# One stored row per token for six experts, shares picked in the expert loop, and attention weights moved to the projection

## The edit

A token's stored row becomes 272 values wide: 256 values, the token's number, its six expert numbers, its six shares and padding. All six scatters of a token read the same row, in `xn` itself; `out_rows` and ScalarE's six copies are gone, and `xn` is written again only after the scatters of two groups earlier have landed. In the expert loop VectorE compares the six numbers with this expert's and sums the matching share. The slots of an expert are read with consecutive slots on consecutive partitions (three pieces of 1088 bytes per partition) instead of three consecutive slots per partition. Routing becomes a class that can also be run inside the small mixture, but no caller passes `route`, so this part of the new code is not built. The small mixture's and the projection's loops over groups are unrolled. The scores read `xt`, and the route stage keeps no `xg`. The attention's weight products move from the end of the first route stage into the projection, in three parts beside groups 1 to 3.

```diff
-ROW = D + 4
-AT, SHARE = D, D + 1
+ROW = D + 16
+AT, EXPERTS, SHARES, PAD = D, D + 1, D + 1 + K1, D + 1 + 2 * K1
...
 route stage, ScalarE
-            def copies(g):
-                rows_free(act, g)
-                act.wait_ge(norm.xn_done, g + 1)
-                for j in range(GT):
-                    last = act.copy(out_rows[g % 2][:, j, :, 0:D],
-                                    norm.xn[g % 2][:, j, :].unsqueeze(1).to_broadcast([P, K1, D]))
-                last.then_inc(copies_done, 1)
...
 route stage, VectorE
+    def xn(self, dve, g):
+        free = [] if g < 2 else [(self.norm.turned, g - 1), (self.scattered[g % 2], 16 * GT * K1 * (g // 2))]
+        self.norm.vector_xn(dve, g, free, g % 2)
...
+        dve.tensor_tensor(rows[:, :, SHARES:PAD], self.exped[:, :, :], self.inverse[:, :, :].to_broadcast([P, GT, K1]),
+                          ALU.mult)
+        dve.tensor_copy(rows[:, :, EXPERTS:SHARES], self.expert[:, :, :])
+        s.then(dve.tensor_copy(rows[:, :, AT], self.token[:, GT * g:GT * g + GT]))
...
 route stage, GpSimd
+    def scatter(self, pool, g):
+        pool.wait_ge(self.slots_done, g + 1)
+        pool.sem_inc(self.begun, 1)
+        for j in range(GT):
+            for k in range(K1):
+                at = self.slot_now[g % 2][:, j * K1 + k:j * K1 + k + 1]
+                pool.indirect_dma_start(out=self.core.slots_x, out_offset=bass.IndirectOffsetOnAxis(ap=at, axis=0),
+                                        in_=self.rows[g % 2][:, j, :], in_offset=None, bounds_check=SLOTS - 1,
+                                        oob_is_err=False).then_inc(self.scattered[g % 2], 16)
...
 expert stage
-        x_view = core.slots_x.rearrange("(e p j) d -> p e (j d)", p=P, j=CT)
+        x_view = core.slots_x.rearrange("(e j p) d -> p e j d", p=P, j=CT)
...
-                act.wait_ge(kept, e + 1)
-                act.copy(row[par][:, :], sent[:, at(e), :, 0].rearrange("p a j -> p (a j)"))
+                act.wait_ge(share_done, e + 1)
+                act.copy(row[par][:, :], row_f[:, at(e), :].rearrange("p a j -> p (a j)"))
...
-                dve.tensor_copy(sent[:, at(e), :, :].rearrange("p a j i -> p (a j) i"), x[par][:, :, AT:AT + 2]
-                                ).then_inc(kept, 1)
+                dve.scalar_tensor_tensor(shares[par][:, :, :], x[par][:, :, EXPERTS:SHARES], numbers[:, at(e)],
+                                         x[par][:, :, SHARES:PAD], ALU.is_equal, ALU.mult).then_inc(shares_done, 1)
+                dve.tensor_copy(row_f[:, at(e), :].rearrange("p a j -> p (a j)"), x[par][:, :, AT]).then_inc(kept, 1)
+                dve.wait_ge(shares_done, e + 1)
+                dve.tensor_reduce(share[:, at(e), :].rearrange("p a j -> p (a j)"), shares[par][:, :, :], AX, ALU.add
+                                  ).then_inc(share_done, 1)
                 dve.wait_ge(w_hi_done, e + 1)
...
 projection (g is the group)
+                if g:
+                    absorbed.products(pe, g - 1)
                 pe.wait_ge(chain, CHAIN * g + CHAIN + 1)
...
+                if g:
+                    absorbed.copies(act, g - 1)
...
-            over_groups(dve, group)
+            for g in range(GROUPS):
+                group(g, g == GROUPS - 1)
+            absorbed.vector(dve)
```

More of the change, by code:

```diff
@@ L182, in __init__ @@
         self.rstd = sb("ln_rstd", [P, GT])
-        self.xn = [sb(f"xn{i}", [P, GT, D]) for i in range(buffers)]
-        self.xg = sb("xg", [P, DK, GW])
+        self.xn = [sb(f"xn{i}", [P, GT, width]) for i in range(buffers)]
+        self.xg = sb("xg", [P, DK, GW]) if keep_xg else None
         self.xt = (xt or sb("xt", [P, DK, TOKENS])) if keep_xt else None
@@ L243, in copy @@
                                   bias=self.shift[:, k:k + 1], scale=self.scale[:, k:k + 1])
-        for k in range(DK):
-            last = copy(self.xg[:, k, :], k)
-        last.then_inc(self.xg_done, 1)
+        if self.xg is not None:
+            for k in range(DK):
+                last = copy(self.xg[:, k, :], k)
+            last.then_inc(self.xg_done, 1)
         if self.keep_xt:
@@ L367, in small_moe_stage, with _ @@
         added = sem("added")
+        if route:
+            route = Route(core, ctx, route, sem, B[7], CLEARED)
+        shared = route and route.shared
         block = ctx.enter_context(nc.Block())
+        if route:
+            @block.sync
+            def _(sp):
+                route.sync(sp)
         if first_use:
@@ L409, in gate_up @@
                 if c == 0:
+                    if route and g >= 2:
+                        pe.wait_ge(route.norm.xt_done, g - 1)
                     turn_weights(g)
@@ L434, in group @@
                     if c == 1 and not last_group:
-                        norm.tensor(pe, g + 1, [(score_read, g + 1), (weight_done, g + 1)])
+                        norm.tensor(pe, g + 1, [(score_read, g + 1), (weight_done, g + 1)] +
+                                    ([(route.score_done, g - 1)] if route and g >= 2 else []))
                     if c == 2 and not last_group:
                         scores(g + 1)
+                    if route and g >= 2:
+                        if c == 0:
+                            route.scores(pe, g - 2)
+                        if c == 3:
+                            route.places(pe, g - 2, [(norm.xg_done, min(g + 2, GROUPS))])
+                    if route and g >= 1 and c == 5:
+                        route.norm.tensor(pe, g - 1, [(score_read, min(g + 2, GROUPS))] +
+                                          ([(route.places_read, g - 1), (route.score_done, g - 1)] if g >= 2 else []), (g - 1) % 2)
             norm.tensor(pe, 0)
@@ L446, in _ @@
                 pe.wait_ge(w_lo_done, 2)
-            over_buffered_groups(pe, group)
+            for g in range(GROUPS):
+                group(g, g % 2, None, g == GROUPS - 1)
+            if route:
+                route.scores(pe, GROUPS - 2)
             for j in range(GT):
                 down(GROUPS - 1, 1, j)
+            if route:
+                before, last = GROUPS - 2, GROUPS - 1
+                route.places(pe, before, [])
+                shared.tensor_start(pe)
+                pe.wait_ge(gated, C0 * GROUPS + 2)
+                pe.wait_ge(weighted, C0 * GROUPS + 1)
+                pe.wait_ge(added, TILES + 1)
+                shared.gate_up(pe, 0, 0)
+                shared.gate_up(pe, 0, 1)
+                route.norm.tensor(pe, last, [(route.score_done, last), (route.places_read, last)], last % 2)
+                shared.gate_up(pe, 0, 2)
+                route.scores(pe, last)
+                shared.down(pe, 0)
+                shared.gate_up(pe, 1, 0)
+                shared.gate_up(pe, 1, 1)
+                route.places(pe, last, [(route.norm.xt_done, last + 1)])
+                shared.gate_up(pe, 1, 2)
+                shared.down(pe, 1)
+                for g in range(2, GROUPS):
+                    for c in range(shared.NC):
+                        shared.gate_up(pe, g, c)
+                    shared.down(pe, g)
+                shared.tensor_end(pe)
         @block.scalar
@@ L474, in group @@
                     act.activation(silu[c % 2][:, :], B[2 * (c % 2)][:, :], ACT.Silu).then_inc(silu_done, 1)
+                    if route and g >= 1 and c == 5:
+                        route.norm.scalar_copies(act, g - 1)
                     act.wait_ge(weighted, n + 2)
@@ L480, in group @@
                         split(g + 1, 1 - par)
+                    if route and g >= 2:
+                        if c == 0:
+                            route.copy_scores(act, g - 2)
+                        if c == 2:
+                            route.exp(act, g - 2)
+                    if route and g >= 1 and c == 4:
+                        route.norm.scalar_std(act, g - 1)
             norm.scalar_std(act, 0)
@@ L493, in _ @@
                 act.copy(w_hi[2][:, :], raw[2][:, :]).then_inc(w_hi_done, 1)
-            over_buffered_groups(act, group)
+            for g in range(GROUPS):
+                group(g, g % 2, None, g == GROUPS - 1)
+            if route:
+                before, last = GROUPS - 2, GROUPS - 1
+                route.copy_scores(act, before)
+                route.exp(act, before)
+                route.norm.scalar_std(act, last)
+                shared.scalar(act, 0, 0)
+                shared.scalar(act, 0, 1)
+                route.norm.scalar_copies(act, last)
+                shared.scalar(act, 0, 2)
+                route.copy_scores(act, last)
+                route.exp(act, last)
+                for g in range(1, GROUPS):
+                    for c in range(shared.NC):
+                        shared.scalar(act, g, c)
         @block.gpsimd
@@ L508, in _ @@
             split(0, 0)
-            over_buffered_groups(pool, group)
+            for g in range(GROUPS):
+                group(g, g % 2, None, g == GROUPS - 1)
+            if route:
+                route.scatter_start(pool)
```

(183 more changed lines are left out.)

279 lines of the change are left out of this document (193 added, 86 removed).

## What the kernel has to compute

```python
def _L1_ffn_ref(hidden_states, gate_w, w_gate, w_up, w_down, sh_gate, sh_up, sh_down):
    # E = 64 experts, 6 per token, N = 2048 tokens, F = 176, D = 256
    C = CAP_FACTOR * ((A + E - 1) // E)                  # 384 slots per expert, A = 12288
    scores = jax.nn.softmax(x @ gate_w.T, axis=-1)
    topk_w, topk_idx = jax.lax.top_k(scores, TOP_K)
    topk_w = topk_w / (topk_w.sum(-1, keepdims=True) + 1e-20)
    ...
    buf = jnp.zeros((E, C, D), x.dtype).at[se, pos_c].add(...x[st]...)
    g = jnp.einsum('ecd,efd->ecf', buf, w_gate)
    u = jnp.einsum('ecd,efd->ecf', buf, w_up)
    eo = jnp.einsum('ecf,edf->ecd', jax.nn.silu(g) * u, w_down)
    gathered = eo[se, pos_c] * (sw * valid.astype(sw.dtype))[:, None]
    y = jnp.zeros_like(x).at[st].add(gathered).reshape(B, S, D)
    return y + _shared_swiglu(hidden_states, sh_gate, sh_up, sh_down)

x = x + 0.5 * _L1_ffn_ref(_layernorm(x, axis=-1), ...)
x = x + _L1_attn_ref(_layernorm(x, axis=-1), ...)
x = x + 0.5 * _L1_ffn_ref(_layernorm(x, axis=-1), ...)
```

## Where the time went without the edit

| what | us |
|---|---|
| device time, median of 2 runs (2786.37 to 2793.61) | 2789.99 |
| the profiled execution's own time | 2788.46 |
| span of the profiled execution | 2786.7 |
| TensorE busy in the span | 2368.0 (85%) |
| VectorE busy | 1886.8 (68%) |
| ScalarE busy | 1591.5 (57%) |
| GpSimd busy | 1305.3 (47%) |
| stretch 860 to 1000 (expert loop): TensorE / VectorE / ScalarE / GpSimd busy | 137.86 / 120.73 / 115.88 / 114.08 |
| the same stretch: granted clock, DMA share | 1.00, 0.82 |
| stretch 640 to 700 (route stage): TensorE / VectorE / ScalarE / GpSimd busy | 45.89 / 22.19 / 20.47 / 46.28 |
| scatter to the slots, one indirect DMA, start to start | 1.27 |
| VectorE subtractions for the attention weights, at 694.60 and 696.81 | 2.29, 1.22 |
| last scatter of the first route stage, start | 704.4 |

### Profiler output for the unedited kernel

How to read it: one execution, slowest core, us unless ns; L and a number is a source line. 1 busy time by engine, 2 the same in 40 slices (tenths; PEclk the granted TensorE clock), 3 DMA queues, 4 the chain that set the end, 5 groups by cost and what they waited for, 6 DMA issues and landing times. The chain is left out here.

```text
span 2786.7 us, 53361 instructions
## 1 busy us (share of the span) xinstructions
PE 2368.0 (85%) x17192; PEld 2042.4 (73%) x17192; DVE 1886.8 (68%) x3680; ACT 1591.5 (57%) x3017; POOL 1305.3 (47%) x1188
## 2 busy tenths in 40 slices
PE   6976659867699997379999999999999774999994
PEld 5864447744699997368888887888788542999994
DVE  5543546454588886658886885888588562788885
ACT  4332224243588886157775775777477351788884
POOL 0000000057488887055553553555355076578885
PEclk9985569977799998689999999999999887999997
DMA  8435100042688886192000000000000022787886
GB/s 316 183 72 82 38 13 1 17 116 102 168 208 203 208 205 150 58 343 100 0 1 1 0 0 1 0 0 1 1 0 0 19 94 90 206 209 202 203 206 170
DMA packets 197043, 277.90 MB, mean 100 GB/s; under 512 B 51456, under 2 KB 137280, under 8 KB 196800
## 3 DMA queue, kind: packets, MB, share of 16 engines
q1 hardware_dynamic: 132416, 225.37, 26.4%
q0 software_dynamic: 64512, 50.96, 9.5%
HBM read 157.42 MB, written 143.79 MB: 108 GB/s over the span
## 5 line engine op out<-in xcount | busy, mean ns | idle before, releaser
L2106 DVE TENSOR_REDUCE att_bias<-low 128x1 f32<-128x1024 f32 x256 | 312.2, 1219 | 182.2 <-PE low L1892 182.1
L2033 ACT CAST att_turned_hi<-high 128x512 fp32r<-128x512 f32 x512 | 275.3, 589 | 255.6 <-PE high L1902 248.0
L1378 POOL DMA_INDIRECT moe_a_sum<-moe_a_e_y,moe_a_e_row x192 | 308.9, 1609 | 84.4 <-issue 63.9
L1378 POOL DMA_INDIRECT moe_b_sum<-moe_b_e_y,moe_b_e_row x192 | 305.2, 1589 | 90.1 <-issue 67.5
L2147 DVE TENSOR_TENSOR att_turned_lo<-high,att_turned_hi 128x512 fp32r<-128x512 f32 x512 | 327.1, 680 | 1.7 <-ACT att_turned_hi L2033 1.7
L2076 POOL TENSOR_TENSOR att_raw<-att_raw,att_cos 128x512 f32<-128x512 f32 x64 | 82.0, 1281 | 485.3 <-ACT att_raw L2008 485.3
L2012 ACT ACTIVATE att_probs<-low,att_bias 128x1024 f32<-128x1024 f32 x256 | 288.7, 1128 | 15.8 <-DVE att_bias L2106 15.7
L1902 PE MATMUL high<-ident,att_probs 128*128 128x128 f32 x2048 | 267.2, 274 | 0.1
L1902 PEld LDWEIGHTS high<-ident,att_probs 128*128 128x128 f32 x2048 | 237.3, 141 | 38.2 <-issue 2.8
L1913 PE MATMUL high<-att_turned_hi,mla_latent 128*128 128x512 f32 x512 | 217.4, 425 | 1.1 <-DVE att_turned_lo L2147 1.1
L1892 PE MATMUL low<-mla_keys_hi,att_query_hi 128*128 128x512 f32 x512 | 207.1, 405 | 10.1 <-POOL att_query_lo L2080 5.3
(11 more groups left out here) (442 smaller groups left out, 6834.4 us busy)
## 6 DMA issues: line engine op xcount, KB each, us to landing
slots_x<-zero SPq DMA_DIRECT2D x128, 390.0 KB, 5.1
moe_a_e_x<-slots_x SPq DMA_DIRECT2D x64, 390.0 KB, 4.2
moe_b_e_x<-slots_x SPq DMA_DIRECT2D x64, 390.0 KB, 4.6
moe_a_e_w<-in_l_gate_up SPq DMA_DIRECT2D x64, 368.0 KB
moe_b_e_w<-in_l_gate_up SPq DMA_DIRECT2D x64, 368.0 KB
moe_a_e_rows<-in_l_down SPq DMA_DIRECT2D x64, 128.0 KB
moe_b_e_rows<-in_l_down SPq DMA_DIRECT2D x64, 128.0 KB
moe_a_e_rows<-in_l_down SPq DMA_DIRECT2D x128, 48.0 KB
```

The costliest lines, as they stand in the source:

```text
L1378: pool.indirect_dma_start(out=core.sums[name][par], out_offset=bass.IndirectOffsetOnAxis(ap=row[par][:, j:j + 1], axis=0), in_=y[par][:, j ...
L2033: act.copy(turned_hi[par][:, 4 * q:4 * q + 4, j * P:(j + 1) * P], B[4 + q][:, :].rearrange("p (c k) -> p c k", k=P)).then_inc(hi_done[q], 1)
L2106: dve.tensor_reduce(bias[:, j % 2:j % 2 + 1], core.scores[j % 2][:, :], AX, ALU.max, negate=True).then_inc(bias_done, 1)
```

## Forecast, written ahead of the run

The prediction took the closed VectorE-ScalarE ring to set the expert loop's 5.76 us step, with TensorE almost full beside it. Its terms summed as 2790 + 31 - 5 + 5 - 4 = 2817 us, range 2796 to 2838.

## On the chip

Run time went up by 1.1%.

| | before | after |
|---|---|---|
| device time, median of 2 runs each (us) | 2789.99 (2786.37 to 2793.61) | 2820.49 (2819.22 to 2821.77) |
| ratio to before, 95% interval | | 1.0112 (1.0090 to 1.0134) |
| span of the profiled execution | 2786.7 | 2820.0 |
| VectorE busy / instructions | 1886.8 / 3680 | 1935.0 / 3944 |
| ScalarE busy | 1591.5 | 1538.1 |

What follows compares the result with a forecast made beforehand.

Steps and rivals of the forecast that it cites:

- the ring: Expert loop: VectorE and ScalarE hand work to each other in a closed ring, taken to have a period of 5.76 us.
- the strongest rival: Expert loop: TensorE alone sets the 5.76 us and VectorE's additions fall into its idle time, 2786 us; no separate chance given.
- the three operations: Expert loop: product, row-number copy and dependent reduction take 0.31 us in place of the copy to `sent`, adding 0.24 us per expert.
- the loop term: Both expert loops: 0.24 us added per expert, over 128 experts 31 us.
- the route stages: Heads of both route stages: waiting and copies leave before the first scatter, -5 us in all; the scatters themselves stay.
- The wait for ScalarE's six copies: Head of each route stage: the first scatter waited for ScalarE's 5.58 us of copies; about 1.4 us of this goes.
- The pair of copies to `xg`: Head of each route stage: one pair of copies leaves, 1.1 us.
- projection and ends: Projection: absorbed products cost +5 us; ends of the expert stages: about 4 us given back.
- The attention weights: Projection: products formerly free under the scatters cost about 3.5 us of VectorE and 2 us of ScalarE, +5 us.
- The ends of the expert stages: Ends of the expert stages, where the scatter-adds had fallen behind: about 4 us given back.

## Looking back

### Why the prediction was right, and which terms were off

The main cause of the measured 30.5 us is the place of VectorE's three small operations (product of match and share, copy of the row numbers, reduction). They stand in a closed ring of VectorE and ScalarE that sets the step of the expert loop, and they lengthened the step from 5.76 to 6.13 us. With the same operations moved to the end of VectorE's step, where it waits for ScalarE anyway, and the rest of the change kept, the kernel took 2788.12 us against 2787.68 for the kernel before on the same chip (ratio 1.0001, 0.9991 to 1.0010). With two such operations added to the kernel before and nothing else changed, it took 2816.43 us (ratio 1.0093).

**Right: the ring sets the step, not TensorE.** The argument came from two rows of the timeline: ScalarE's cast waited 0.78 us for VectorE in every step, and VectorE 0.55 us for ScalarE, with neither waiting for TensorE in these rows. TensorE's 98% of busy time pointed the other way, and the strongest rival, that it hides the additions (2786 us), rested on that. Leaving 0.36 us of matmuls per expert out of the kernel before left the time at 2789.40 us (ratio 1.0005) and the step at 5.76 us. But TensorE stood close behind: with the operations moved out of the ring the steps were 5.86 us in the mean, many of them 5.70 and 5.81 us in turn, and ScalarE waited for TensorE.

**Mis-sized, and low: the three operations.** I put 0.24 us per expert on them; they added 0.37 us. The trio took 0.44 us from its first start to the next operation (902.32 to 902.76), not 0.31. The reduction started 0.35 us after the product it waits for, not 0.22: that value came from a dependent pair with nothing between the two, and here the copy stands between them. (The 0.1 us for an independent successor, which the prediction read from the route stage, is in none of the rows given there; the row of the expert loop has 0.07 us.) In the first, unrolled step of the loop the same trio took 0.35 us, with the copy at 0.16 us; why the looped steps take 0.09 us more was not tried. The Trainium skill, page "VectorE: DVE Perf Modes", section "The TRN2 errata", gives the duration of an fp32 `tensor_tensor` as (N + 151) / 0.96 ns, checked there at 512 and 2048 values. Estimates by it are 924 ns at 736 values (`w_lo`: 911 to 919 ns measured) and 164 ns at 6 values (the sum that was added to the kernel before: 154 to 159 ns measured), so the traces agree within 2% and 6%. The ring, however, pays the distance to the next start and not the duration: 0.07 us behind the old copy, which itself takes 0.15 us, and 0.24 us where the next operation waits for an earlier result (904.80 to 905.04 in the kernel before with two operations added).

**Missed: the long steps.** At 0.37 us over about 122 steady steps the loss would be 45 us. The two loops lost 35.4 us, because the eight steps of the kernel before in which an engine waited for scatter-adds to land (together 8.9 us above 5.76) were absent in the slower loop. With the slots read as before and the step at 6.13 us they stayed absent (2823.14 us), so not the new layout but the slower pace gave them back; with two operations added to the kernel before (old rows, old layout, 6.07 us) one of the eight was left. How the pace does it is argued, not tested alone: before, the three scatter-adds of an expert with their shortest gaps filled 5.56 to 5.76 us of each 5.76. One set, from 853.42, came after a pause of 1.13 us and took 5.72 us of work instead of 4.85, and at 863.67 ScalarE waited 1.41 us for scatter-adds to land. At 6.13 us a pause of 1.29 us, at 859.49, was made up within the next two sets, and neither engine of the ring waited for it. That the loop term came out near is therefore partly luck, since the two errors nearly cancelled: 31 us forecast, 35.4 measured.

**Mis-sized: the route stages.** Forecast were -5 us for both, measured -2.0 and -0.5. The first scatter came 1.8 and 1.9 us earlier where 2.5 were forecast. The wait for ScalarE's six copies of each row gave 1.4 us in each stage, as forecast. The pair of copies to `xg` gave 0.4 us instead of 1.1: the matmuls of the scores then waited, by the profile, for the load of a weight of the shared expert (until 559.16 and 2234.25). What I left out: the expert stage began 0.8 us later behind the last scatter in both stages; its queue now loads the expert numbers ahead of the first slots (not tried separately). The buffer that is normalised is now also the buffer that the scatters read. In the first stage the third group's normalisation waited 3.12 us for them and GpSimd 1.52 us for that group's slots, but in the second stage GpSimd had no such wait, and from the first scatter to the last the stages changed by -0.9 and +0.6 us. The 96 scatters per stage, 123 to 125 us, set this part before and after.

**Right: projection and ends.** The attention weights cost 5.4 us in the projection where 5 were forecast. At the first route stage's end they had lain under the scatters. The ends of the expert stages gave 5.6 us back, 4 were forecast: 0.8 us in each from the last `xt_lo` to the start of the last scatter-add (22.8 to 22.0), and 2.0 us in each behind it (18.7 to 16.7, and 22.6 to 20.7). Putting the old slot layout back cost 1.2 us of each of the latter, so this part belongs mostly to the layout. The 0.8 us belong to the slower step: with two operations added to the kernel before, and the old layout, it took 21.9 to 22.0 us as well.

The sum of my terms was 27 us, the measured difference of the medians 30.5 us and of the two profiled spans 33.3 us, and 2820.49 us lies in the range of 2796 to 2838 us.

### What to carry to other kernels

Where two engines hand work to each other in every step, add up the ring before asking which engine is busiest: an engine at 98% can be following and one at 86% can set the step. A tiny operation in such a ring costs the distance to the next start in every step, here 0.07 us where nothing waits and 0.2 to 0.35 us where something small waits for something small, so place it where its engine waits for the partner anyway, and let nothing small wait for something small between the two ends of the ring. A buffer that transfers read directly saves a copy, but the next writer then waits for the transfers.

### What the runs showed that I had not expected

A VectorE operation that depends on nothing started 0.07 us after a small one; one that waits for it 0.31 to 0.35 us after it, with another in between. One that waits for it with nothing in between started 0.21 us after it. A loop 0.37 us slower per step lost all its long steps at waits for scatter-adds, 8.9 us. And from the last scatter-add to the next stage the kernel after took 16.7 us, 17.9 us with the old layout and the rest of the change, and 18.7 us before the change; I have not looked for the reason.
